# One adapter's product moved from in front of the convolution to behind it

**Profile.** The page is one execution under the profiler, slowest core; times in us unless marked ns, Lnnn a source line. Parts: engine busy times, 40 slices in busy tenths (PEclk is TensorE's granted clock), DMA queues, the critical chain, the costliest instruction groups (busy, mean ns, idle before and its releaser), DMA issues.

```text
span 481.9 us, 7611 instructions
## 1 busy us (share of the span) xinstructions
PE 471.4 (98%) x2898; PEld 402.3 (83%) x2898; DVE 189.4 (39%) x355; ACT 121.4 (25%) x189; POOL 39.4 (8%) x72
## 2 busy tenths in 40 slices
PE   7999999999999999999999999999999999999995
PEld 6999998888888888878888888788888888889894
DVE  7942236525242372322333723214326314123345
ACT  1420006432323251112221521121124121122110
POOL 2010000000001001020100010111000011114100
PEclk9999999999999999999999999999999999999999
DMA  8949989721200212042312111333031033317432
GB/s 237 405 143 393 345 292 432 299 88 44 87 1 8 86 44 69 26 106 82 92 46 87 44 30 63 92 92 87 15 120 45 1 94 92 94 35 230 152 132 88
DMA packets 22541, 59.26 MB, mean 123 GB/s; under 512 B 3028, under 2 KB 7412, under 8 KB 20980
## 3 DMA queue, kind: packets, MB, share of 16 engines
q1 hardware_dynamic: 17396, 41.08, 23.5%
q0 software_dynamic: 5120, 17.83, 13.2%
HBM read 52.40 MB, written 6.50 MB: 122 GB/s over the span
## 4 chain that ended last, share of the span: by engine, by line
PE 87%; DMA 5%; DVE 2%; issue 2%; SPq 1%; POOLq 1%; ACT 1%; POOL 0%; DVEq 0%
PE gate_ps L849 8%; PE down_ps L858 8%; PE down_ps L859 8%; PE down_ps L857 8%; PE up_ps L850 8%; PE up_ps L849 8%; PE up_ps L851 8%; PE gate_ps L850 8%; PE gate_ps L851 8%; PE down_ps L952 6%; PE z_ps L779 3%; DMA we_sb<-we 1%; DMA mb<-aw_dram 1%; DMA stage<-wgu 1%; PE s_ps L919 1%
## 5 line engine op out<-in xcount | busy, mean ns | idle before, releaser
L408 DVE TENSOR_TENSOR prod_sb<-gate_sb,up_ps 128x512 f32<-128x512 f32 x44 | 30.2, 687 | 207.3 <-PE up_ps L851 207.3
L858 PE MATMUL down_ps<-h_lo,wd_hi 128*128 128x512 f32 (+1 forms) x220 | 76.2, 347 | 0.0
L859 PE MATMUL down_ps<-h_hi,wd_lo 128*128 128x512 f32 (+1 forms) x220 | 76.2, 347 | 0.0
L857 PE MATMUL down_ps<-h_hi,wd_hi 128*128 128x512 f32 (+1 forms) x220 | 76.2, 346 | 0.0
L849 PE MATMUL gate_ps<-y_hi,w_hi 128*128 128x512 f32 x176 | 70.6, 401 | 0.2 <-DVE y_lo L396 0.2
L672 ACT ACTIVATE gate_sb<-gate_ps 128x512 f32<-128x512 f32 x44 | 26.3, 598 | 176.5 <-PE gate_ps L851 176.5
L850 PE MATMUL gate_ps<-y_lo,w_hi 128*128 128x512 f32 x176 | 68.7, 390 | 0.0
L851 PE MATMUL gate_ps<-y_hi,w_lo 128*128 128x512 f32 x176 | 68.6, 390 | 0.0
L849 PE MATMUL up_ps<-y_hi,w_hi 128*128 128x512 f32 x176 | 68.5, 389 | 0.0
L851 PE MATMUL up_ps<-y_hi,w_lo 128*128 128x512 f32 x176 | 68.5, 389 | 0.0
L850 PE MATMUL up_ps<-y_lo,w_hi 128*128 128x512 f32 x176 | 68.5, 389 | 0.0
(11 more groups left out here) (126 smaller groups left out, 465.5 us busy)
## 6 DMA issues: line engine op xcount, KB each, us to landing
mb<-aw_dram POOLq DMA_DIRECT2D x52, 272.0 KB, 3.3
toep<-k_dram SPq DMA_DIRECT2D x16, 512.0 KB, 5.4
we_sb<-we SPq DMA_DIRECT2D x6, 1024.0 KB, 9.1
stage<-wgu SPq DMA_DIRECT2D x11, 512.0 KB, 5.3
uy<-ut SPq DMA_DIRECT2D x4, 1024.0 KB, 7.8
out<-x SPq DMA_DIRECT2D x16, 256.0 KB, 2.2
xt_sb<-xt SPq DMA_DIRECT2D x14, 256.0 KB, 2.8
mb_end<-aw_dram POOLq DMA_DIRECT2D x12, 272.0 KB, 3.4
```

What stands on the lines that cost most here:

```text
L408: dve.tensor_tensor(prod_sb[:, :], gate_sb[:, :], up_ps[:, :], ALU.mult).then_inc(prod_done, 1)
L857: pe.matmul(sums, wd_hi[:, f % 2, d], h_hi[:, f % 2, tok], start=start, stop=False, skip_group_check=True)
L858: pe.matmul(sums, wd_hi[:, f % 2, d], h_lo[:, f % 2, tok], start=False, stop=False, skip_group_check=True)
L859: return pe.matmul(sums, wd_lo[:, f % 2, d], h_hi[:, f % 2, tok], start=False, stop=(f == F - 1), skip_group_check=True)
```

**Starting point.**

- time, median of 3: 483.33 us (483.22 to 484.69)
- profiled execution, span: 481.9 us
- TensorE busy: 471.4 us (98%)
- VectorE busy: 189.4 us (39%)
- ScalarE busy: 121.4 us (25%)
- granted TensorE clock, all 40 slices: 9 (90% or more of full)
- adapter product L919, TensorE idle before it: 4.8 us in 4 waits
- convolution L952, idle before it: 0.3 us

**Reference program.**

```python
# block 0: a long convolution over L = 512 (state-space kernel of H = 32 heads), masked by length, then a gated FFN
x = x + ffn(s4d(x, lengths))           # s4d: K = 2 Re(sum_n Cs exp(dtA * l)); y = (causal conv(u, K) + D u) * mask
                                       # ffn: h = silu(y Wg^T) * (y Wu^T), D_FF = 1376; h Wd^T
# block 1: each of the 64 sequences picks one of 8 adapter weights, then a routed low-rank product
w = weight[adapter_ids]                # 8 x 512 x 512
c = einsum("bsi,boi->bso", x, w)
logits = einsum("bsd,ed->bse", c, route_w)         # 8 experts, top 1
h = einsum("bsd,erd->bser", c, A)                  # rank 16
out = x + einsum("bser,eor->bso", one_hot(top1) * logit * h, Bw)
```

**Patch.** The product of adapter 6 and its copy out of PSUM move behind the convolution, in front of those of adapter 7. The first tile's gate products write the banks of adapter 6, so TensorE now waits for that copy before the tile. The load of adapter 6's weights stays where it was.

```diff
@@ scalar (ACT)
                 copy_aw(e)
             act.wait_ge(k_done, 1)
             act.activation(k_sb[:, H // 2:H, :].rearrange("a h b -> a (h b)"), k_ps[1][0:NA, :], ACT.Copy).then_inc(k_copied, 1)
-            for e in range(5, E - 1):
-                copy_aw(e)
+            copy_aw(5)
             act_split_w(act, 0)
...
             act.wait_ge(conv_done, PAIRS)
             act_split_y(act, 0)
+            copy_aw(E - 2)
             copy_aw(E - 1)
@@ tensor (PE)
             last.then_inc(k_done, 1)
 
             aw(5)
-            aw(6)
 
             pe.wait_ge(ut_in, 16)
             pe.wait_ge(k_ready, 2)
@@ tensor (PE)
                 for s in range(4):
                     conv(i * 4 + s, s, False)
+            aw(6)
             aw(7)
+            pe.wait_ge(aw_copied, E - 1)
             pe_tile(pe, 0, True)
```

**Predicted.** TensorE, busy 98% of the span, was taken as the bound, with the filter's memory round trip also limiting the convolution's start. +3.73 - 0.45 - 0.98 = +2.3 us, less at most 0.1, gave 485.6 us, range 484.9 to 486.5.

**Effect.** The kernel now needs 1.1% more time.

The changed kernel takes 488.36 us (median of 4, 488.29 to 490.85) against 483.37 us (median of 4, 483.22 to 484.69): +4.99 us, ratio 1.0107, 95% interval 1.0087 to 1.0127. The change makes the kernel slower, by more than the 2.3 us that were forecast. The profiled execution has a span of 486.7 us against 481.9.

A forecast was written before the change was run, and what follows sets the result against it.

The forecast's parts named there:

- The gap: In front of the convolution, where adapter 6's product stood: TensorE idle some 3.9 us, with no cost in the sum.
- a lower clock after it: After the idle 3.9 us in front of the convolution: a lower clock would cost more than forecast; no size given.
- No earlier start: At the convolution's start: it still waits for the first Toeplitz block and starts at 37.1 to 37.2 us, at most 0.1 earlier.
- the strongest way to a kernel not slower: At the convolution's start: Toeplitz block there early, start 3.7 us sooner, sum -1.4 us, 481.9 us; faster 0.04, same 0.08.
- The work behind the convolution: Between convolution and first tile: adapter 6's product adds 3.73 us, less 0.45 and 0.98 us of covered waits, +2.3 us.
- The added wait for the copy of adapter 6: Before the first tile: costs nothing, as ScalarE makes the copy right after its y_hi pieces, 82.2 to 82.9 us.

The follow-up runs named there:

- the seven executions of that kernel: Changed kernel with half of adapter 6's product (16 recorded products) run extra in front of the convolution, result unused: 488.38 us, ratio 1.0090 against the kernel before.

**Why the prediction missed by half.**

**The gap was seen and not priced.** This is the step that failed. The forecast was +2.3 us (485.6 us), and the change cost 4.99 us. The forecast said that TensorE would stand idle some 3.9 us in front of the convolution, and named a lower clock after it only as a way in which the time might come out higher, with nothing in the sum. It leaned on the page of the kernel before, with full clock in all 40 slices although the adapter products had waited 4.8 us in four waits. That is no evidence on this gap, and the 4.8 us, which the table of the profile before has too, are misread: they are two waits, counted once for the products (PE) and once for their weight loads (PEld), here with the number of waits and the longest one behind the total:

```profile
PEld s_ps L919 <- DMA we_sb<-we: 2.6, 2, 2.0
PE s_ps L919 <- DMA we_sb<-we: 2.2, 2, 1.8
```

The products waited 2.2 us in two waits, 1.8 us in the longest; the new gap is 3.79 us. In the trace the clock fell to half some 3 us into the idle time, and it stayed low until some 6 us of convolution had run. That cost about 2.5 us, and a Toeplitz load that came 0.44 us late made the convolution 3.0 us longer (42.12 us against 39.12).

**This is the main cause of the miss, and about half of the outcome.** In the trace, of the 5.04 us by which the first tile's up products start later, 2.68 us come from the convolution (3.00 us longer, started 0.32 us sooner) and 2.36 us from the product moved behind it. When the gap was filled with the same product run for nothing, the clock stayed full and the kernel took 485.88 us, +2.2 us over the kernel before. When the gap alone was made, with nothing moved behind the convolution, it took 486.62 us, +2.9 us, and the mean clock was below full in each of ten executions (0.993 or 0.996). Together that is 5.1 us; the change costs 4.99 us. The Trainium skill, in the page "TensorE: Matmul & The Clock Gate", section "What's actually happening", puts it so: "the default state is throttled, and activity releases the throttle". The traces agree: granted clock 0.50 after the idle 3.79 us, 1.00 again after some 6 us of products.

**No earlier start: right.** The convolution waits for its first Toeplitz block, and that comes by way of the filter, its write and its read back. The block landed at 37.06 us before and 36.74 after, and the convolution began 0.14 us later both times. The 0.32 us came with a filter that was done 0.25 us sooner (its products start at 27.16 us, not 27.41). The outcome that the forecast held to be the strongest way to a kernel not slower, a convolution that starts 3.7 us sooner and a gain of 1.4 us, did not come about.

**The work behind the convolution: right, in size too.** The sum was +3.73 us for the product, less 0.45 us for a wait for weights that it covers, less 0.98 us that the tile's first gate products lost before to waiting for y_lo, and that it covers too: +2.3 us. The trace has +2.36 us from the end of the convolution to the first up product, and the kernel with the gap filled has +2.2 us in its time. The gate products now run through in 2.86 us (86.39 to 89.25) instead of 3.71.

**The added wait for the copy of adapter 6: free, as said.** ScalarE made the two copies at 84.61 and 84.89 us, right after its y_hi pieces, and TensorE was busy with adapter 7 until 86.39.

**What stays open.** Why the Toeplitz loads of the later pairs come late when the convolution's first part is slow. There are four buffers for the blocks, so each load is issued three pairs of heads ahead of its use, some 7.2 us at 2.41 us a pair. The longest load took 7.2 us before, 7.4 after and 7.7 with the gap alone, so there is next to nothing to spare; what made the loads longer is not shown. The profiled executions in which the clock fell had such waits (0.44 us, and 1.15 us with the gap alone), the ones that kept it had at most 0.29 us. No run took the loads apart from the clock.

**What to carry to other kernels.**

Work that fills a wait of TensorE is not free to take away, even where nothing waits for it: look how long the engine would stand idle, compare that with the longest idle time of the products themselves after which the trace still shows a full clock (1.8 us here), and where it is longer, give the products behind it at half speed a price in the sum. Here 3.7 us of unneeded products saved 2.5 us, and half of them saved next to nothing in the median. Moving work from a stretch that waits for a transfer to one where TensorE is the limit costs its full duration, less the waits that it covers there; that sum can be read from the trace before, to 0.1 us here.

**What the runs showed of the hardware.**

After 3.8 us without a product the granted clock was 0.50, and it took some 6 us of back-to-back products (36.88 to about 42.9 us) to get back to 1.00; with the gap alone it took some 5 us (36.97 to about 42.1). The fall came about 3.0 us after the last product in the changed kernel (33.1 to 36.1 us), and about 2.2 us after it with the gap alone (33.1 to 35.3). An idle time of 2.33 us left it at 1.00 in the profiled execution, but four of the seven executions of that kernel had a mean clock of 0.991 to 0.996 and took over 488 us, so one profiled execution does not show that a gap of such a length is safe. The kernel before loses some clock now and then too: of its 22 executions on that chip the three with a mean clock of 0.995 or 0.996 took 484.85 to 486.33 us, against a median of 483.69.

The record of the granted clock isn't to be trusted at the start of these traces. In the kernel before it reads 1.00 from 0 us on, yet the first 18 instructions of 128 columns came 0.22 us apart (4.21 us in all), and the next 16, of 136 columns, took 2.79 us. Later 16 of 136 columns took 2.02 us, 0.116 us apart. The weight loads of the first 18 took 0.33 us each in the median, as long as the longest of the changed kernel's convolution (0.34 us), against 0.19 us otherwise. By these intervals TensorE ran at about half speed for its first 5 us, an estimate.

```profile
1.44 4.21 PE L927 MATMUL z_ps<-idle_sb 128*128 128x128 f32 x18 [1.44 <-DVE idle_sb L595]
5.58 2.79 PE L919 MATMUL gate_ps<-ra_sb,we_sb 128*128 128x136 f32 x16
8.21 2.02 PE L919 MATMUL up_ps<-ra_sb,we_sb 128*128 128x136 f32 x16
```
